# A macaron block (FFN, gated EMA attention, FFN) on eight cores: VectorE's order of work around the second half's Wo projection

### Which function is being tuned?

```python
# x: (32, 2048, 1024)
x = x + 0.5 * ffn(layernorm(x))
x = x + attn(layernorm(x))
x = x + 0.5 * ffn(layernorm(x))

def attn(x):
    q, v = x @ Wq.T, x @ Wv.T
    state = ema_scan(sigmoid(beta), v)        # along the sequence, per head
    y = q * state
    y = (y - mean(y)) * rsqrt(var(y) + 1e-5) * ln_gamma + ln_beta
    y = y * silu(x @ Wg.T)
    return y @ Wo.T

def ffn(x):                                   # hidden size 3072
    return (silu(x @ wg.T) * (x @ wu.T)) @ wd.T
```

### What was edited?

VectorE handles only chunks 0 to 3 of half A's third LayerNorm before it multiplies half B's y by the gate; chunks 4 to 7 are handled during half B's Wo adds, two of them behind the adds of chunk 1 (with the reciprocal root) and two behind those of chunk 2.

```diff
@@ attention(s), VectorE
             v.wait_ge(wo_add, att_no(s, 0, NC - 1, 1))
             for i in range(4):
                 moments(X[0], MV[0], 2 * i, 2)
-            for i in range(4):
+            for i in range(2):
                 norm_step(6 * s + 4, 0, i)
             gate_y(s, 1, 0)
             gate_y(s, 1, 1)
             for c in range(NC):
                 wo_adds(s, 1, c)
+                if c == 1 or c == 2:
+                    norm_step(6 * s + 4, 0, c + 1)
                 if c:
                     v.wait_ge(wo_add, att_no(s, 1, c - 1, 1))
                     moments(X[1], MV[1], c - 1, 1)
```

### Where does the old version spend its time?

One profiled execution on the slowest core, in us unless ns is written; L12 is line 12 of the kernel. 1 busy time (PEld: TensorE's weight loads), 2 busy tenths in 40 slices (PEclk: granted clock), 3 DMA queues, 4 the chain that ended last, 5 costly groups with the idle time before them and its releaser, 6 DMA issues.

```text
span 4966.6 us, 62073 instructions; the slowest of 8 cores (4964.4 to 4966.6 us)
## 1 busy us (share of the span) xinstructions
PE 4874.6 (98%) x22528; PEld 2206.7 (44%) x22528; DVE 1873.8 (38%) x3808; ACT 626.9 (13%) x1027; POOL 59.6 (1%) x103
## 2 busy tenths in 40 slices
PE   6999999999999999999999999999999999999999
PEld 2444444444444444444444444444444444444444
DVE  2332574223233267322323326732232432672222
ACT  1111021111111102111111110211111111121111
POOL 1000000000000000000000000000000000000000
PEclk9999999999999999999999999999999999999999
DMA  9767564243434245324343425432434342544322
GB/s 194 126 101 149 132 149 123 77 127 94 127 94 94 77 96 130 106 77 127 94 127 94 94 77 118 107 106 94 111 111 110 94 94 77 132 109 101 93 93 72
DMA packets 453801, 534.66 MB, mean 108 GB/s; under 512 B 349824, under 2 KB 349824, under 8 KB 453248
## 3 DMA queue, kind: packets, MB, share of 16 engines
q10 hardware_dynamic: 82944, 332.44, 21.7%
q1 hardware_dynamic: 344400, 111.21, 13.3%
q0 software_dynamic: 26160, 87.04, 9.3%
HBM read 439.37 MB, written 60.82 MB: 101 GB/s over the span
## 4 chain that ended last, share of the span: by engine, by line
PE 98%; ACT 0%; SPq 0%; DVE 0%; DMA 0%; issue 0%; DVEq 0%; POOL 0%; ACTq 0%; POOLq 0%
PE BANK L463 67%; PE BANK L492 27%; PE BANK L527 5%; ACT HW L598 0%; SPq L358 0%; DMA X<-x 0%; DVE HW L763 0%; DVE BN L666 0%; DMA XN<-XS 0%; DVE X L749 0%; DVE XS L700 0%; DVE RT L691 0%; DVE MV L671 0%; POOL o L336 0%; DVEq L761 0%
## 5 line engine op out<-in xcount | busy, mean ns | idle before, releaser
L463 PE MATMUL BANK<-XN,RNG 128*128 128x512 bf16 x15360 | 3324.4, 379 | 48.3 <-DMA XN<-XS 48.3
L463 PEld LDWEIGHTS BANK<-XN,RNG 128*128 128x128 bf16 x15360 | 1503.5, 98 | 1862.3 <-issue 51.9
L492 PE MATMUL BANK<-HW 128*128 128x512 bf16 x6144 | 1331.3, 379 | 0.0
L732 DVE TENSOR_TENSOR HW<-SG,BANK 128x512 bf16<-128x512 bf16 x768 | 527.8, 687 | 1858.9 <-PE BANK L463 1852.8
L492 PEld LDWEIGHTS BANK<-HW 128*128 128x128 bf16 x6144 | 601.2, 98 | 724.9
L587 ACT ACTIVATE SG<-BANK 128x512 bf16<-128x512 f32 x768 | 458.5, 597 | 3435.9 <-PE BANK L463 3424.0
L749 DVE SCALAR_TENSOR_TENSOR X<-BANK,X 128x512 bf16<-128x512 f32 x512 | 354.1, 692 | 899.9 <-PE BANK L492 899.8
L527 PE MATMUL BANK<-RNG,HW 128*128 128x512 bf16 x1024 | 231.2, 389 | 35.7 <-DVE HW L763 35.7
L666 DVE BATCH_NORM_STATS2 BN<-X 128x6 f32<-128x512 bf16 x384 | 240.4, 678 | 14.2 <-DMA X<-x 13.5
L527 PEld LDWEIGHTS BANK<-RNG,HW 128*128 128x128 bf16 x1024 | 102.0, 100 | 164.2 <-issue 49.5
L618 ACT ACTIVATE GATE<-BANK 128x512 bf16<-128x512 f32 x128 | 74.9, 595 | 681.1 <-PE BANK L463 679.5
(11 more groups left out here) (30 smaller groups left out, 295.1 us busy)
## 6 DMA issues: line engine op xcount, KB each, us to landing
RNG<-wgu_b ACTq DMA_DIRECT2D x348, 512.0 KB, 3.7
HW<-wd_b ACTq DMA_DIRECT2D x116, 768.0 KB, 12.5
o<-X POOLq DMA_DIRECT2D x15, 2048.0 KB, 9.1
RNG<-wvq_b ACTq DMA_DIRECT2D x56, 512.0 KB, 3.5
RNG<-wgu POOLq DMA_DIRECT2D x36, 512.0 KB, 21.0
X<-x POOLq DMA_DIRECT2D x16, 1024.0 KB, 28.0
RNG<-wgt_b ACTq DMA_DIRECT2D x28, 512.0 KB, 4.1
RNG<-wo_b ACTq DMA_DIRECT2D x28, 512.0 KB, 4.9
```

Of the source, the lines that this page charges most:

```text
L463: mm = t.matmul(out, w[:, 128 * k:128 * (k + 1)], XN[u][:, T * k + 512 * g:T * k + 512 * (g + 1)], start=(k == 0), stop=(k == KC - 1))
L492: mm = t.matmul(out, H[:, T * i + 128 * c:T * i + 128 * (c + 1)], WD[:, D * i + 512 * n:D * i + 512 * (n + 1)], start=(i == 0), stop=(i == ...
L732: v.tensor_tensor(H[:, T * m + 512 * g:T * m + 512 * (g + 1)], SG[:, o:o + 512], bank("up", f, hs, m, g), ALU.mult).then_inc(h_out, 1)
```

### What were the times without the change?

| | |
|---|---|
| median of 3 timed runs | 5342.72 us |
| lowest and highest | 4976.68, 5577.96 us |
| profiled execution, its own time | 4968.22 us |
| its span, slowest core (all eight: 4964.4 to 4966.6) | 4966.6 us |
| granted TensorE clock, mean of a core | 0.995 to 0.996 |
| TensorE matmuls (PE) busy | 4874.6 us, 98% |
| TensorE idle ahead of the Wo matmuls (L527), for VectorE's product of y and gate (L763) | 35.7 us, four waits, longest 9.3 |
| VectorE (DVE) busy | 1873.8 us, 38% |
| ScalarE (ACT) busy | 626.9 us, 13% |
| mean of the 16 DMA engines' traffic | 108 GB/s |

### What did the forecast say?

TensorE was taken to bound the kernel, busy 98%, except for one wait per sequence, 35.7 us in all. From the profiled 4968.22 us, less 24 and 3, with a few us for differing executions: 4944 us, range 4925 to 4970.

### Faster or slower?

Faster: a run takes 0.59% less time than it did.

The changed kernel takes 4944.59 us (median of 6 runs, 4938.82 to 5453.52); the kernel before, run beside it, 5159.7 us (median of 6, 4969.47 to 5577.96). Both medians and both upper ends are raised by runs in which the cores of one die, or of both, were clocked lower, so here and in the experiments only the other runs are compared: their ratio is 0.9941, 95% interval [0.9929, 0.9953], about 29 us off 4970. The profiled execution took 4942.57 us against 4968.22.

The account below looks back on a forecast made before the run.

Parts of the forecast that it names:

- the second half of that LayerNorm: Ahead of half B's products: taking chunks 4 to 7 (5.96 us) out shrinks TensorE's wait; four times 6.0, 24 us.
- The slow start: Wo of B's 128 matmuls took 30.64 us behind the wait, 27.63 without; a shorter stop returns 3 us over four sequences.
- The base of the sum: The profiled 4968.22 us of the kernel before, from which 24 and 3 us were taken to predict 4944.
- chance of 0.95: Whole kernel: time within 2%; faster by over 2% had 0.03, slower by over 2% 0.02.
- the two terms: Wo of half B: 24 us of shorter waits ahead of it and 3 us of its slow matmuls, over four sequences.
- the allowance: Whole kernel: a few us added to the forecast time for the difference between executions.
- Nothing is paid back: Under Wo's 27.6 us: about 6 us of moved work fits; chunks turned by about 770, read from about 776.
- The way to end slower: Moved chunks' transposes land after 23.7 us, at 786; the FFN waits 9.5 us each time, 38 lost against 24, 4982 us.

### Why was the prediction right in its mechanism and wrong in its base?

**The main cause.** In each of the four sequences TensorE, busy for 98% of the span, stopped 8.7 to 9.3 us between half B's gate projection and its Wo, because VectorE did four chunks of half A's next LayerNorm (6 us) before it multiplied y by the gate. With the products first TensorE stops 2.8 to 3.3 us. The waits fell from 35.7 to 11.9 us, and that is 23.8 of the 29 us by which the median core got shorter (4965.2 to 4936.3). The prediction took the second half of that LayerNorm out of the path, 6.0 us four times, 24 in all, and this step was right. Two variants show that this wait is the cause. With the products of the first token half moved ahead but those four chunks still done before Wo's adds, the ratio to the kernel before was 0.9937 against 0.9941. With 4.1 us of superfluous VectorE work ahead of the products in each sequence and the rest as changed, the waits were 29.4 us and the time 4963 to 4964 us, so 24 of the 29 us were gone again.

**The slow start: right in kind, mis-sized.** Behind a stop Wo's matmuls begin slowly. The prediction counted 3 us of that as returned over the four sequences, a size taken from no row; the median core got back about 5 (28.9 less 23.8), and the cores differ. On core 3 the four Wo stages of half B took 30.64, 29.59, 29.15 and 30.63 us before, and after the change, from the timeline:

```profile
744.23 29.43 PE L527 MATMUL BANK<-RNG,HW 128*128 128x512 bf16 x128 [3.32 <-DVE HW L763]
1964.56 27.79 PE L527 MATMUL BANK<-RNG,HW 128*128 128x512 bf16 x128 [2.96 <-DVE HW L763]
3183.07 27.79 PE L527 MATMUL BANK<-RNG,HW 128*128 128x512 bf16 x128 [2.78 <-DVE HW L763]
4401.57 27.79 PE L527 MATMUL BANK<-RNG,HW 128*128 128x512 bf16 x128 [2.77 <-DVE HW L763]
```

On core 1, the slowest of that execution, with the same stops:

```profile
746.05 29.47 PE L527 MATMUL BANK<-RNG,HW 128*128 128x512 bf16 x128 [3.33 <-DVE HW L763]
1966.43 30.69 PE L527 MATMUL BANK<-RNG,HW 128*128 128x512 bf16 x128 [2.97 <-DVE HW L763]
3187.85 29.27 PE L527 MATMUL BANK<-RNG,HW 128*128 128x512 bf16 x128 [2.79 <-DVE HW L763]
4407.86 27.79 PE L527 MATMUL BANK<-RNG,HW 128*128 128x512 bf16 x128 [2.79 <-DVE HW L763]
```

Core 3 got back 7.2 us (120.0 less 112.8) and core 1 2.2 (119.4 less 117.2). That is most of why the slowest core, core 1, ended at 4941.0 and core 3 at 4934.7: 4.4 of the 6.3 us are these stages, and 1.4 its longer wait at the start (49.8 against 48.4). The granted clock of the second sequence shows the difference, the stop and the stretch behind it, first core 3, then core 1 (stretch, length, TensorE busy and matmuls, PEclk, DMA share, GB/s):

```profile
1961.60:1964.60 3.00, 0.04 (x1) 1.00 1.02 195
1964.60:1971.00 6.40, 6.40 (x30) 1.00 0.67 151
```

```profile
1963.40:1966.40 3.00, 0.06 (x1) 0.85 1.04 195
1966.40:1973.00 6.60, 6.57 (x18) 0.55 0.63 149
```

The same 3 us stop left the clock at 2.4 GHz on core 3 and sent it to 1.2 GHz for most of the next 6.6 us on core 1. The Trainium skill says in "TensorE: Matmul & The Clock Gate", Part 1, that matmuls of 512 columns start 426.7 ns apart at the low level and 215.7 at the full one. The trace agrees: weight loads, one for each matmul, are 0.43 us apart behind the first stop of 9.28 us before the change, and 128 matmuls took 27.63 us (0.216 each) where TensorE had not stopped. The same part of that page of the Trainium skill says that how many matmuls run slowly differs between runs of one kernel. The two cores above show such a difference within one execution.

**The base of the sum: the step that failed.** The prediction took its 24 and 3 us from the 4968.22 us of one profiled execution, allowed a few us for the difference between executions, and put the time at 4944. It never set that beside the measured time of the kernel before, three runs with a median of 5342.72 us (4976.68 to 5577.96). Read against that median, 4944 claims 399 us or 7.5%, which the change neither did nor could do, as the waits that it shortens are 35.7 us in all; it also goes against the prediction's own chance of 0.95 for a time within 2%. The runs showed a change of 0.6%, about 29 us. The step should have been put as a difference, 27 us or 0.5%. That 4944 met the measured median of 4944.59 so closely is in part luck: the two terms were 2 us short in sum, the allowance has no row behind it, and the six runs of the changed kernel lie between 4938.82 and 5453.52.

**Nothing is paid back: right, by a margin.** The prediction had the moved chunks written by 762 and turned by 770, needed from 776, and VectorE's adds up to 5 us behind the matmuls. They were written by 764.2 and turned by 769.3, and FFN 2 began at 775.36; the adds of chunk 2 began at 762.07, about 5.4 us late against the pace of the four adds before them. The waits list has no row for the moved chunks, nor one for a free bank.

**The way to end slower: real, but for another reason.** The prediction feared that transposes of the moved chunks would land as late as the slowest of the trace, 23.7 us. In the changed kernel theirs took 3.0 to 5.1 over all cores and sequences. With all eight chunks moved under the adds the fear came true in 10 of 32 cases (8 cores, four sequences): TensorE stopped 1.1 to 14.4 us for the last transpose. On one core its issue started 0.3 us behind FFN 2's first weight loads, it took 12.8 us to land and TensorE stopped for 9.81; on another it started 1.4 us ahead of them and landed in 3.1. The late landings go with the end of the issue and not its start: on a third core it started 1.5 us ahead but took 2.68 us instead of 1.2 to 1.3, and landed in 13.3. So what the cases show is a date and no slow draw of the transfer: the last issue should be over before those loads start. Whether it is depends in part on a draw after all, as single issues took up to 3.0 us; the changed kernel leaves about 9 us for that (766.5 to 775.7 on core 1).

### What carries over to other kernels?

Where a bound engine stops for a product whose other input has long been ready, look at what stands ahead of that product in the in-order queue; putting it first is worth the length of what it overtakes, as far as the stop lasts that long. Where the overtaken work goes matters little as long as its own readers do not wait. Work that feeds a transfer must keep clear of the next burst of loads: one step later, the same work cost 9 to 14 us on single cores, and the slowest core sets the time. When the time before scatters, forecast the gain and not a time, and say which run it is counted from.

### What did the runs show of the hardware?

- A stop of 2.8 to 3.0 us of TensorE lowered its clock on some cores and not on others in the same execution (core 1 0.55 in the 6.6 us behind it, core 3 1.00). In the changed kernel Wo of B took 29.08 to 30.71 us behind 7 of the 24 such stops and 27.79 behind the other 17. Stops of 7.0 to 7.7 us lowered it in all four sequences on core 3 (0.64 to 0.71), and on all eight cores Wo of B took 29.07 to 30.69 us behind them, against 27.63 without a stop.
- A transpose from SBUF to SBUF landed in 3.1 us beside little traffic and in 12.8 us when it was issued just behind a burst of weight loads, three of 512 KB at first and four of 768 KB behind them. Over 32 cases it took 3.1 to 4.8 us where its issue ended ahead of the burst or up to 0.34 us behind its start, and 8.6 to 17.5 where it ended 1.2 to 1.7 us behind. That the burst is what delayed it was read from the order of the issues; no run took the burst away.
- The issue of one such transpose takes 1.2 to 1.3 us on SyncE's queue, and now and then up to 3.0; what makes it long no run shows.
